# Operand rows written group by group from their own ten gathers, with smaller last-layer chunks and a third operand set

**Trace summary.** One profiled execution on the slowest core, in us unless ns is written; L12 is line 12 of the kernel. 1 busy time (PEld: TensorE's weight loads), 2 busy tenths in 40 slices (PEclk: granted clock), 3 DMA queues, 4 the chain that ended last, 5 costly groups with the idle time before them and its releaser, 6 DMA issues.

```text
span 520.0 us, 7082 instructions
## 1 busy us (share of the span) xinstructions
PE 418.3 (80%) x2304; PEld 223.2 (43%) x2304; DVE 291.2 (56%) x454; ACT 286.9 (55%) x915; POOL 316.8 (61%) x324
## 2 busy tenths in 40 slices
PE   0005293589797499799999998989999999999967
PEld 0001031234343155355555454545555656565546
DVE  3306516276674785667775756676667575666000
ACT  0002053438387277466676775766777566666652
POOL 4777777777777777777777777777777720000000
PEclk9999676879799699799999999999999999999989
DMA  8364754888876887888878868887788688850000
GB/s 234 73 172 115 207 143 120 221 237 218 220 232 177 244 262 189 232 242 232 257 214 229 237 196 224 245 242 242 204 217 257 172 252 250 230 183 1 1 1 0
DMA packets 41387, 99.12 MB, mean 191 GB/s; under 512 B 9979, under 2 KB 15589, under 8 KB 41222
## 3 DMA queue, kind: packets, MB, share of 16 engines
q1 hardware_dynamic: 29458, 89.85, 59.0%
q0 software_dynamic: 10240, 5.26, 6.8%
q10 hardware_dynamic: 1652, 3.56, 2.6%
HBM read 90.77 MB, written 7.87 MB: 190 GB/s over the span
## 4 chain that ended last, share of the span: by engine, by line
POOL 45%; PE 31%; issue 14%; DMA 5%; ACT 2%; SPq 1%; DVE 0%; ACTq 0%
POOL gath L177 45%; PE bank_H L361 14%; PE bank_C L361 10%; PE bank_G L361 5%; DMA xh<-xs_d 3%; DMA gath<-in_table,ids_sb 1%; PE bank_T L368 1%; ACT gq L260 1%; SPq L209 1%; PE bank_X L376 1%; DMA base_sb<-in_base 1%; ACT pq L260 1%; ACT top L260 0%; SPq L195 0%; SPq L199 0%
## 5 line engine op out<-in xcount | busy, mean ns | idle before, releaser
L237 DVE TENSOR_TENSOR z<-op 117x512 f32<-117x512 f32 x448 | 280.9, 695 | 179.9 <-DMA op<-xs_d 122.3
L177 POOL DMA_INDIRECT gath<-in_table,ids_sb x320 | 316.6, 989 | 102.2 <-issue 97.2
L361 PE MATMUL bank_H<-z,w1s 117*64 117x512 f32 x896 | 228.9, 642 | 0.0
L260 ACT ACTIVATE pq<-bank_G 64x240 f32<-64x240 f32 (+1 forms) x192 | 64.5, 336 | 68.2 <-PE bank_G L361 62.2
L361 PEld LDWEIGHTS bank_H<-z,w1s 117*64 117x64 f32 x896 | 59.1, 144 | 98.0 <-issue 77.0
L376 PE MATMUL bank_X<-ident_f,xh 78*128 78x78 f32 x128 | 16.8, 260 | 92.2 <-DMA xh<-xs_d 92.2
L361 PEld LDWEIGHTS bank_G<-xblk,hx 128*103 128x103 f32 x512 | 67.2, 168 | 52.5 <-issue 46.2
L361 PE MATMUL bank_G<-xblk,hx 128*103 128x156 f32 x512 | 83.6, 306 | 1.6 <-ACT gq L260 0.9
L260 ACT ACTIVATE gq<-bank_G 39x156 f32<-39x156 f32 (+5 forms) x288 | 80.3, 279 | 3.3
L260 ACT ACTIVATE xblk<-bank_X 32x156 f32<-32x156 f32 x256 | 74.3, 290 | 2.2
L260 ACT ACTIVATE hx<-bank_X 128x156 f32<-128x156 f32 x64 | 19.3, 302 | 80.6 <-PE bank_X L376 77.6
(11 more groups left out here) (19 smaller groups left out, 66.0 us busy)
## 6 DMA issues: line engine op xcount, KB each, us to landing
op<-xs_d SPq DMA_DIRECT2D x160, 468.0 KB
gath<-in_table,ids_sb POOLq DMA_INDIRECT x320
xh<-xs_d SPq DMA_DIRECT2D x32, 156.0 KB
xs_d<-gath SPq DMA_DIRECT2D x48, 80.0 KB
xs_d<-gath SPq DMA_DIRECT2D x56, 40.0 KB
w2f<-in_w ACTq DMA_DIRECT2D x1, 1280.0 KB, 9.7
wt_sb<-in_wt ACTq DMA_DIRECT2D x1, 512.0 KB, 11.6
xs_d<-gath SPq DMA_DIRECT2D x8, 64.0 KB
```

The lines of the kernel that those rows point to most:

```text
L177: pool.indirect_dma_start(out=gath[:, b % NG, j, :], out_offset=None, in_=table, in_offset=bass.IndirectOffsetOnAxis(ap=ids_sb[:, j, b:b + ...
L237: nc.vector.tensor_tensor(z[:, n, cols], op[:, k % NO, a, cols], op[:, k % NO, b, cols], ALU.mult).then_inc(s_z, 1)
L260: return nc.scalar.activation(dst, src, ACT.Copy)
L361: return nc.tensor.matmul(dst, lhsT, rhs, start=first, stop=last)
```

**Starting point.**

| what | us |
|---|---|
| median of 3 runs | 521.97 (521.21 to 523.91) |
| the profiled execution | 521.81 |
| its span | 520.0 |
| TensorE matmul busy | 418.3 (80%) |
| VectorE busy | 291.2 (56%) |
| ScalarE busy | 286.9 (55%) |
| GpSimd busy | 316.8 (61%) |
| bytes moved by DMA | 99.12 MB, 190 GB/s over the span |

**Computes.**

```python
e = jnp.stack([tbl_f[ids[:, f]] for f in range(39)], axis=1)     # (1024, 39, 32)
def _cin_layer(h0, h, W):
    Wr = W.reshape(F0, Fi, K)
    return jnp.einsum('bid,bjd,ijk->bkd', h0, h, Wr)
conv1 = _cin_layer(x, x, W1)                                     # 128 maps
hidden1, final1 = conv1[:, :64, :], conv1[:, 64:, :]
conv2 = _cin_layer(x, hidden1, W2)                               # 128 maps
z = jnp.sum(jnp.concatenate([final1, conv2], axis=1), axis=2)    # (1024, 192)
h = jnp.concatenate([z, dense_ctx], axis=1)
h = jnp.maximum(h @ W_top1 + b_top1, 0.0)
h = jnp.maximum(h @ W_top2 + b_top2, 0.0)
y = h @ W_top3
```

**Change tried.** Ten gathers now hold exactly one group: gather i has fields 4i to 4i+3 for the 32 samples. A group's rows are written as soon as its own ten gathers have landed, by three DMAs, in runs of 32 numbers (128 bytes), and nothing of the next group is written before its reads are issued. The last layers run in chunks of 4 groups, the last two of 2, on a ring of 8. There are three sets of operand rows instead of two. TensorE transposes the rows after the first three products and the hidden maps, and ScalarE copies the hidden transpose before it places the rows.

```diff
-    RING = 16
-    CHUNKS = [(0, 8), (8, 16), (16, 24), (24, 28), (28, 32)]
+    AGAIN = -(-(TURN - 3) // 4)
+    XROWS = F + 4 * (AGAIN + 1)
+    RING = 8
+    MOST = max(b - a for a, b in CHUNKS) * G
...
-    NG, NX, NO = 4, 4, 2
+    NG, NX, NO = 4, 4, 3
+    GATHER, WRITE = 16 * NI, 16 * 3
...
         @block.gpsimd
-            for b in range(NB):
-                if b >= NG:
-                    k = last_granule(b - NG)
-                    pool.wait_ge(s_x[k % NX], written(k))
-                for j in range(RUN):
+            for k in range(NK):
+                if k >= NG:
+                    pool.wait_ge(s_x[(k - NG) % NX], WRITE * ((k - NG) // NX + 1))
+                for i in range(NI):
                     pool.indirect_dma_start(
...
         @block.sync
             for k in range(NK):
-                for b in range(batches_ahead(k - 1), batches_ahead(k)):
-                    write_units(b)
-
-                sp.wait_ge(s_x[k % NX], written(k))
+                rows = xs_d[k, 0:4 * NI, :].rearrange("(i q) (s d) -> (q s) i d", q=4, d=D)
+                more = xs_d[k, F:F + 4 * (AGAIN + 1), :].rearrange("(i q) (s d) -> (q s) i d", q=4, d=D)
+                sp.wait_ge(s_gath[k % NG], GATHER * (k // NG + 1))
+                sp.dma_start(rows, gath[:, k % NG, :, :]).then_inc(s_x[k % NX], 16)
+                sp.dma_start(more[G:P, 0, :], gath[G:P, k % NG, 0, :]).then_inc(s_x[k % NX], 16)
+                sp.dma_start(more[:, 1:1 + AGAIN, :], gath[:, k % NG, 1:1 + AGAIN, :]).then_inc(s_x[k % NX], 16)
+
+                sp.wait_ge(s_x[k % NX], WRITE * (k // NX + 1))
                 if k >= NO:
                     sp.wait_ge(s_z, 2 * NP * (k - NO + 1))
...
         @block.scalar
                 if k > 0:
                     copy_hidden(k - 1)
+                if k > 0:
+                    copy_hiddenT(k - 1)
                 if k < NK:
                     place_x(k)
                 if k > 0:
-                    copy_hiddenT(k - 1)
                     copy_pg(k - 1)
...
         @block.tensor
                 if k < NK:
-                    transpose_x(k)
                     if k == 0:
                         pe.wait_ge(s_const, 1)
                     main(k, (0, 1, 2))
                 if k > 0:
                     transpose_hidden(k - 1)
                 if k < NK:
+                    transpose_x(k)
                     main(k, (3, 4))
...
-CONV2_ENDS = [12, 20, 26, 29, 33]
-FINAL1_AT = [13, 21, 27, 30, 33]
-MLP1_AT = [14, 22, 27, 30, 33]
-MLP2_AT = [15, 23, 28, 31, 33]
+CHUNKS = [(0, 4), (4, 8), (8, 12), (12, 16), (16, 20), (20, 24), (24, 28), (28, 30), (30, 32)]
+CONV2_AT = [[(4 * c + 5, 0, 10), (4 * c + 6, 10, 20)] for c in range(6)] + [[(29, 0, 20)], [(31, 0, 20)], [(33, 0, 20)]]
+CONV2_ENDS = [at[-1][0] for at in CONV2_AT]
+FINAL1_AT = [4 * c + 7 for c in range(6)] + [30, 31, 33]
+MLP1_AT = [4 * c + 7 for c in range(6)] + [30, 32, 33]
+MLP2_AT = [4 * c + 8 for c in range(6)] + [31, 32, 33]
```

More of the change, by code:

```diff
@@ L1, in build @@
-def build(nc, ctxT, ids, base, table, w1a, w1b, ident, w2, w1fa, w1fb, wt1c, wt1f, bt1, wt2, bt2, wt3, out):
+def build(nc, ctxT, ids, table, w1a, w1b, ident, w2, w1fa, w1fb, wt1c, wt1f, bt1, wt2, bt2, wt3, out):
     from contextlib import ExitStack
@@ L33, in build @@
     TILES = 2 * TH
[L34 to L37, removed]
+    NI = ids.shape[2]
     PL = len(SHIFTS)
@@ L45, in build @@
     TURN = max(first + (BLOCKS - 1) * step for first, step in SHIFTS)
-    XROWS = TURN + F
-    RING = 16
-    CHUNKS = [(0, 8), (8, 16), (16, 24), (24, 28), (28, 32)]
+    AGAIN = -(-(TURN - 3) // 4)
+    XROWS = F + 4 * (AGAIN + 1)
+    RING = 8
+    MOST = max(b - a for a, b in CHUNKS) * G
     NM = 2 + MC1 + MC2 + 1
-    NG, NX, NO = 4, 4, 2
[L54 to L77, removed]
-    for b in range(NB):
[L79 to L85, removed]
+    NG, NX, NO = 4, 4, 3
+    GATHER, WRITE = 16 * NI, 16 * 3
     xs_d = nc.dram_tensor("xs_d", (NK, XROWS, COLS), FP32, kind="Internal").ap()
@@ L97, in sem @@
             return ctx.enter_context(nc.semaphore(name))
-        ids_sb = sb("ids_sb", [P, RUN, NB], I32)
-        base_sb = sb("base_sb", [P, NB], I32)
+        ids_sb = sb("ids_sb", [P, NK + 1, NI], I32)
         ident_f = sb("ident_f", [P, P])
@@ L112, in build @@
         bt2_sb = sb("bt2_sb", [P, MC2])
-        gath = sb("gath", [P, NG, RUN, D])
+        gath = sb("gath", [P, NG, NI, D])
         op = sb("op", [ROWS, NO, PL, COLS])
@@ L126, in build @@
         y_sb = top[96:97, :]
-        c2_sb = sb("c2_sb", [K2, 8 * G])
-        r1 = sb("r1", [P, MC1, 8 * G])
-        r2 = sb("r2", [P, MC2, 8 * G])
+        c2_sb = sb("c2_sb", [K2, MOST])
+        r1 = sb("r1", [P, MC1, MOST])
+        r2 = sb("r2", [P, MC2, MOST])
         bank_H = [pb("bank_H0"), pb("bank_H1")]
@@ L171, in _ @@
             pool.wait_ge(s_idx, 1)
-            for b in range(NB):
-                if b >= NG:
-                    k = last_granule(b - NG)
-                    pool.wait_ge(s_x[k % NX], written(k))
-                for j in range(RUN):
+            for k in range(NK):
+                if k >= NG:
+                    pool.wait_ge(s_x[(k - NG) % NX], WRITE * ((k - NG) // NX + 1))
+                for i in range(NI):
                     pool.indirect_dma_start(
-                        out=gath[:, b % NG, j, :], out_offset=None, in_=table,
-                        in_offset=bass.IndirectOffsetOnAxis(ap=ids_sb[:, j, b:b + 1], axis=0)).then_inc(s_gath[b % NG], 16)
+                        out=gath[:, k % NG, i, :], out_offset=None, in_=table,
+                        in_offset=bass.IndirectOffsetOnAxis(ap=ids_sb[:, k, i:i + 1], axis=0)).then_inc(s_gath[k % NG], 16)
         @block.sync
@@ L183, in _ @@
             sp.dma_start(ids_sb[:, :, :], ids).then_inc(s_ids, 16)
-            sp.dma_start(base_sb[:, :], base).then_inc(s_ids, 16)
             def plane(k, first, step):
                 return bass.AP(xs_d.tensor, (k * XROWS + first) * COLS, [[COLS, F], [step * COLS, BLOCKS], [1, COLS]])
[L190 to L199, removed]
-            for k in range(NK):
-                for b in range(batches_ahead(k - 1), batches_ahead(k)):
-                    write_units(b)
-                sp.wait_ge(s_x[k % NX], written(k))
+            for k in range(NK):
+                rows = xs_d[k, 0:4 * NI, :].rearrange("(i q) (s d) -> (q s) i d", q=4, d=D)
[5 more added lines that the diff above has]
+                sp.wait_ge(s_x[k % NX], WRITE * (k // NX + 1))
                 if k >= NO:
@@ L219, in _ @@
         def _(dve):
-            dve.wait_ge(s_ids, 32)
-            nc.vector.tensor_tensor(ids_sb[:, :, :], ids_sb[:, :, :], base_sb[:, :].unsqueeze(1).to_broadcast([P, RUN, NB]),
+            dve.wait_ge(s_ids, 16)
+            nc.vector.tensor_tensor(ids_sb[:, 0:NK, :], ids_sb[:, 0:NK, :], ids_sb[:, NK:NK + 1, :].to_broadcast([P, NK, NI]),
                                     ALU.add).then_inc(s_idx, 1)
@@ L536 @@
     rows = BLOCKS * fields
-    run, lanes = 16, 128
-    padded_fields = 40
+    granule, quads = 32, 4
+    groups = -(-fields // quads)
     padded = np.concatenate([w1[:, :hidden], np.zeros((1, hidden), w1.dtype)])
@@ L559 @@
     starts = np.cumsum([0] + [t.shape[0] for t in tables])
-    field_of = np.arange(padded_fields) % fields
-    idx = ids[:, field_of].reshape(batch // run, run, padded_fields).transpose(0, 2, 1).reshape(-1, lanes, run).transpose(1, 2, 0)
-    base = np.tile(starts[field_of], batch // run).reshape(-1, lanes).T
+    field_of = [f % fields for f in range(groups * quads)]
+    idx = ids[:, field_of].reshape(batch // granule, granule, groups, quads).transpose(3, 1, 0, 2)
+    base = np.repeat(starts[field_of].reshape(groups, quads).T[:, None, None, :], granule, axis=1)
+    idx = np.concatenate([idx, base.astype(idx.dtype)], axis=2)
     arrays = {
         "ctxT": np.asarray(inputs["dense_ctx"]).T,
-        "ids": idx,
-        "base": base.astype(np.int32),
+        "ids": idx.reshape(quads * granule, batch // granule + 1, groups).astype(np.int32),
         "table": np.concatenate(tables),
@@ L583 @@
     out = nc.dram_tensor("out_y", (batch, 1), mybir.dt.float32, kind="ExternalOutput").ap()
-    build(nc, aps["ctxT"], aps["ids"], aps["base"], aps["table"], aps["w1a"], aps["w1b"], aps["ident"], aps["w2"],
+    build(nc, aps["ctxT"], aps["ids"], aps["table"], aps["w1a"], aps["w1b"], aps["ident"], aps["w2"],
           aps["w1fa"], aps["w1fb"], aps["wt1c"], aps["wt1f"], aps["bt1"], aps["wt2"], aps["bt2"], aps["wt3"], out)
```

**Outcome.** The edit cost 13.8% of the run time.

The changed kernel takes 595.88 us (median of 4 runs, 590.33 to 597.99) where the kernel before takes 522.82 us (median of 4). The ratio is 1.138, with a 95% interval of 1.130 to 1.147: 73 us slower.

A forecast was written before the change was run, and what follows sets the result against it. Gathers, with DMA reads right behind, set group starts in the first half; TensorE bounds only the later half. 22 + 31 x 15.5 + 15.2 + about 25 = 543 us; predicted 540 us, 80% range 470 to 585.

The forecast's parts named there:

- a write issued only after the reads of the group before it: SyncE's queue, every group: the write must land before its own reads; if queued behind reads, a group costs about 15.5 us.
- the strongest way to the other side: Writes slip in between reads in flight, gathers pace every group at 12.9 us; time about 463 us.
- The prediction's sum: Whole kernel: 22 + 31 x 15.5 + 15.2 + about 25 = 543 us.
- The first reads at 22 us: Start: group 0 waits for ten gathers instead of 16, so reads start about 7.7 us sooner, near 22 instead of 29.7.
- The spacing of 15.5 us: Each group: 15.2 us of reads plus 3.0 of write, less some 2.7 of overlap, above the gathers' 12.9.
- The landing of the last reads: Last group: its reads take 15.2 us from first issue to landing, as in the kernel before.
- The end: After the last reads land: about 25 us for the last group's remaining work.
- the small last chunk takes about 4 us off the 25.7 us: After the last Gram product: perhaps 4 us less, with 64 columns instead of 128 and the other chunks already run.
- the third operand set: Operand buffers: a third set removes a wait on products, not the wait for written rows; no size given.

**Why the prediction was right in its direction and too small.**

The main cause of the 73 us is the order of writes and reads on SyncE's queue. A group's rows are now written behind the reads of the group before it and waited for ahead of its own reads, so that write and reads stand in line in every group. The read issues are 16.2 us apart instead of 13.6, and 31 times the 2.6 us is 81 us; the first reads come 5.8 us sooner, and the end is as long as it was, 67.0 us from the last read issue to the output. Some 24 of the 81 us go with the runs of 128 bytes, 0.78 us for a group in this order; the rest is the order. With the write put back one group ahead and everything else of the change kept, the spacing was 13.5 us and the kernel 2.6% slower than before instead of 13.8%. With only that order put into the kernel before, its spacing was 15.75 us and the kernel 10% slower.

The prediction had put the cost there: a write issued only after the reads of the group before it, which must land before the group's own reads start. That step was right. As the strongest way to the other side it had writes that slip in between reads in flight, with 463 us; no whole write does so in the turns read from the trace. In one turn of the kernel after, a write issued 5 us after the reads began landed 1.5 us after they ended. It did not merely share the DMA engines with them: of the packets under 512 bytes, most of them its own, 298 started in the first 4 us after its issue began (289 to 293 us), and 1717 in the 4 us in which the reads ran out (296 to 300 us). The Trainium skill's page "DMA: Bandwidth & Descriptors", section "Queues, rings and completion order", has it that a DMA engine consumes the descriptors of a ring in order; the packets' starts agree with that. With the write ahead, the kernel still took 533.8 us and not 463: the spacing was 13.5 us instead of 12.9, and the end was as badly mis-sized there.

The prediction's sum was 543 us, and the output was issued at 593.4 us. Two of its terms failed, the spacing of the groups and the end. Term by term:

- The first reads at 22 us came at 23.9: gathers and write together were about 2 us longer than put down.
- The spacing of 15.5 us was mis-sized. It took 15.2 us of reads and 3.0 us of write, less 2.7 us of overlap, an estimate with no row behind it. The measured 16.2 us is 0.7 us more for a group, 22 us over 31. The 3.0 us was taken from a write in runs of 2 KB, and the cost of runs of 128 bytes was put nowhere: the first group's write, with no reads in front of it, now took 3.7 us. With the runs made 1280 and 640 bytes long in the same order, the spacing was 15.43 us and the kernel 25 us faster, so the 15.5 us was near the spacing of long runs.
- The landing of the last reads was about right: 14.7 us after their issue for 15.2.
- The end was the worst term: 25 us for the rest after the last reads landed, where the trace has 52.3 us (541.07 to 593.38). The step that failed was that the small last chunk takes about 4 us off the 25.7 us from the Gram product beside group 31's last products to the output. The change added 20.7 us instead. Three things were missed, and one run shows them together: with the last two chunks joined to one of four groups this stretch took 26.9 us instead of 46.4, and the kernel 577.9 us instead of 595.9. First, the chunk of groups 28 and 29 doesn't run behind as the prediction had it, but stands inside the end, since its products are issued after group 31's. Second, the 4 us rest on the last chunk having 64 columns instead of 128, as if its products then cost less. Forty of them took 4.68 us, forty of 128 columns in the kernel before 4.63 us, both at a granted clock of 1.00 (the clock that TensorE was given, as a share of 2.4 GHz). Splitting a chunk in two thus about doubled the time of these products. Third, the clock fell to 0.50 inside the end, where forty products of 64 columns took 8.79 us. How the 20 us divide among the three no run shows.

These terms are +2, +22, -0.5 and +27 us: 50 us, from 543 to 593.

The prediction had the third operand set remove a wait on products and not this one. SyncE's wait at every group was indeed for rows, and its list of waits has no entry for products any more, where before it had 24.3 us. Whether the third set removed it is open: the kernel before with only the order changed has two sets and no such wait either. The other moves on TensorE and ScalarE did not lengthen the groups; with the write ahead, they ran at 13.5 us, where it was 13.6 before.

**What to carry to other kernels.**

Where data goes through DRAM and back on one queue, issue the write a step ahead of the reads that need it: here a write that had to land before the next reads could start waited until the reads in front of it were through, and a group took 16.2 us instead of the 13.5 with the write a step ahead. A third set of target buffers didn't help here, since the wait was for the source. Before making the last pieces of work smaller, look at what the small products take in the trace, and at what else is issued in the end.

**What the runs showed of the hardware that was not expected.**

TensorE's clock fell to half in the end and stayed there. Windows of the kernel after (us, length, then busy time and count of TensorE, its weight loads, VectorE, ScalarE and GpSimd; the granted clock, DMA share, GB/s):

```profile
550.00:560.00 10.00, 7.84 (x101) 7.12 (x101) 0.00 (x0) 2.08 (x6) 0.00 (x0) 0.97 0.01 2
560.00:570.00 10.00, 8.01 (x40) 7.46 (x39) 0.00 (x0) 5.68 (x19) 0.00 (x0) 0.67 0.00 1
570.00:580.00 10.00, 9.60 (x47) 8.90 (x46) 0.00 (x0) 0.84 (x3) 0.00 (x0) 0.50 0.01 2
580.00:595.00 15.00, 12.51 (x97) 11.56 (x96) 0.00 (x0) 2.71 (x10) 0.00 (x0) 0.50 0.00 0
```

The granted clock of 0.50 is the lower level, 1.2 GHz. The fall came after a stretch with gaps (7.84 and 8.01 us busy of 10), and the clock stayed there to the end, while the engine ran products of 64 and 32 columns, 9.60 us busy of 10 in one window. Forty products of 64 columns took 8.79 us there and 4.68 us ahead of the fall. With the write one group ahead and the same small chunks the clock was 0.50 in the last 17 us, too. With a last chunk of four groups the engine went through such gaps too (6.20 us busy of 10), and the clock was 0.77 and then 0.92, with products of 128 and 64 columns running:

```profile
560.00:570.00 10.00, 6.20 (x33) 5.72 (x34) 0.00 (x0) 4.95 (x16) 0.00 (x0) 0.77 0.01 2
570.00:583.00 13.00, 10.57 (x113) 9.22 (x112) 0.00 (x0) 3.18 (x10) 0.00 (x0) 0.92 0.00 0
```

The kernel before, with the same last chunk, had 0.83 from 500 to 510 us (6.68 us busy of 10) and then 1.00 to its end. Which property of the small chunks keeps the clock low no run shows.

Products of 64 columns need as many weight loads as products of 128, and in the window from 570 us these loads are busy 8.90 us of 10 (the second busy time). The Trainium skill's page "TensorE: Matmul & The Clock Gate", section "Back-to-back issue gap", says that the spacing in a stream of loads and products is set by both; the 4.68 us of 64 columns and 4.63 us of 128 agree, though no run changed the loads alone.

SyncE's issue itself stretches behind a write of many short runs while reads are in flight. The DMA of 12 KB behind the write of 128-byte runs took 4.30 us to issue at the median of the kernel after, and 0.73 us for the first group, with no reads in front. With the runs made 1280 and 640 bytes long it took 0.48 us at the median. With the write ahead, in short runs, the five reads took some 7 us to issue instead of 4.2, and SyncE's queue has 62% of that kernel's chain of waits.
